# Starting the next unit's softmax earlier, other slots on TensorE, and unit 1's additions on two engines

### What is the reference?

```python
# 1. conditioned channel mix: 64 x 64 weights per batch from an 8-way softmax
att = softmax(gelu(gelu(cond @ W0 + b0) @ W1 + b1) @ W2 + b2)
mixed = einsum('boi,bih->boh', einsum('bk,koi->boi', att, weight), x) + (att @ bias_k)[:, :, None]
# 2. attention inside one token: 32 queries (d) against 32 keys (e)
q = einsum('bsD,Ddh->bsdh', mixed, Wq) + bq       # 32 "heads" h, summed away below
k, v = mixed @ Wk + bk, mixed @ Wv + bv            # 32 values each per token
p = softmax(einsum('bsdh,bse->bsde', q, k) / sqrt(32), axis=-1)
o = einsum('bsde,bse->bsd', p, v)                  # 32 values per token
x = x + repeat(o, 32 times each)                   # back to 1024
# 3. grouped convolution over the 1024 columns (9 taps, 4 groups of 16 channels)
u = conv1d(x, weight, pad=4, groups=4) + (c_weight @ cond)[..., None] + bias
# 4. linear layer with 4-bit weights
x = x + u @ (scale * (unpack(packed_weight) - zero_point)).T + bias
```

### What does the change do?

The scores, the subtraction and the exponential of tile 0 of a unit are taken out of the iteration in which that unit is attended to, and put at the end of the iteration before; `exp` of tile 1 moves in ScalarE's list. `project` goes from slots 1 and 6 to 0 and 2, `mix` from 13 to 6, `conv` and `transpose_u` one slot sooner in part, with slots of their own for d = 1. For unit 1 GpSimd adds only the three columns of each group of four that lie in one place, and VectorE adds the fourth for all groups in two operations (`add_edges`); two of its `c_low` go from VectorE to GpSimd; half of its transfers of o, and the load of unit 6's x, are issued from ScalarE's queue.

```diff
         def added(p, g):
-            return G * p + g + 1 if p < TU else TU * G + 3 * (G * (p - TU) + g + 1)
+            return G * p + g + 1 if p <= TU else 3 * G + 3 * (G * (p - 3) + g + 1)
+        def lowered(p, g):
+            return G * p + g + 1 if p < TU else G * p + g - 1
         def rows_of(v, p, g):
...
             return w_ffn[:, :, 512 * half:512 * half + 512].rearrange("p r (q e) -> p r q e", e=2)[:, :, :, nibble]
-        Z_SLOT = (1, 6)
-        CONV_SLOT = (3, 5, 8, 10)
-        UT_SLOT = (7, 9, 11, 12)
-        MIX_SLOT = 13
+        Z_SLOT = (0, 2)
+        CONV_SLOT = (3, 5, 7, 9)
+        UT_SLOT = (6, 8, 10, 12)
+        MIX_SLOT = 6
         @block.sync
...
                 if u >= 2:
-                    eng.wait_ge(s_cl, G * u)
+                    eng.wait_ge(s_cl, lowered(u - 1, G - 1))
                 eng.dma_start(xc[:, u % 2, :, :, :], xc_in[u]).then_inc(s_xc[u % 2], 16)
...
                 eng.wait_ge(s_add, added(max(a - 1, 1), G - 1))
-                for r in range(R):
+                for r in range(R if a > 1 else R // 2):
                     eng.dma_start(o_c[r * CG:(r + 1) * CG, a % 2, :, :, :].rearrange("c n g d -> c (n g) d"),
...
                     save_o(i, 0)
-                    if 2 <= i < NU - 1:
+                    save_o(i, 1)
+                    spread_o(i)
+                    if i < NU - 1:
                         load_c(i + 1)
-                    save_o(i, 1)
-                    if i == 1:
-                        load_x(6)
-                    spread_o(i)
-                    if i == 1:
-                        load_c(2)
                     if i < NXN:
...
                 eng.tensor_tensor(x4[:, :, :, 0:3], x4[:, :, :, 0:3], o.unsqueeze(3).broadcast_to([P, UB, DH, 3]), ALU.add).then_inc(s_add, 1)
+                if p == TU:
+                    return
                 eng.tensor_tensor(x4[0:64, :, :, 3], x4[0:64, :, :, 3], o[0:64], ALU.add).then_inc(s_add, 1)
...
                     add_o(p, 3)
-                    if p > TU:
-                        c_low(p, 2)
-                        c_low(p, 3)
+                    c_low(p, 2)
+                    c_low(p, 3)
                     for t in range(TU):
...
                 eng.wait_ge(s_add, added(p, g))
+                if p == TU and g == 0:
+                    eng.wait_ge(s_edge, 2)
                 if p >= TU:
...
             z_copy(4)
+            eng.dma_start(xt[:, 0, :, :], xt_in[6]).then_inc(s_x[0], 16)
+            eng.wait_ge(s_ow, 32)
+            eng.wait_ge(s_add, TU * G)
+            for r in range(R // 2, R):
+                eng.dma_start(o_c[r * CG:(r + 1) * CG, 1, :, :, :].rearrange("c n g d -> c (n g) d"),
+                              o_dram[1].rearrange("(k c) d -> c k d", c=CG)).then_inc(s_oc[1], 16)
             exp(2, 0)
-            exp(2, 1)
             z_copy(5)
...
                 c_high(p, 0)
-                c_high(p, 1)
-                if b > 1 and a < NU:
-                    exp(a, 0)
+                if b > 1:
+                    c_high(p, 1)
+                if a < NU:
+                    exp(a, 1)
+                if b == 1:
+                    c_high(p, 1)
+                if 1 < b < NU - 5:
+                    z_copy(b + 5)
                 c_high(p, 2)
                 u_copy(p, 0)
-                if b > 1 and a < NU:
-                    exp(a, 1)
                 c_high(p, 3)
                 u_copy(p, 1)
-                if 1 < b < NU - 5:
-                    z_copy(b + 5)
                 u_high(p, 0)
...
                 u_high(p, 2)
+                if b > 1 and a + 1 < NU:
+                    exp(a + 1, 0)
                 u_high(p, 3)
+                if b == 1:
+                    exp(3, 0)
         @block.vector
...
                 eng.tensor_tensor(x, copies(p, g), x, ALU.add).then_inc(s_add, 1)
+            def add_edges():
+                eng.wait_ge(s_xc[1], 16)
+                eng.wait_ge(s_oc[1], 16 * R)
+                for rows, at in ((slice(0, 64), 1), (slice(64, P), 0)):
+                    x = xc[rows, 1, :, :, at:at + P].rearrange("p n g (d j) -> p n g d j", j=4)[:, :, :, :, 3 * at]
+                    eng.tensor_tensor(x, x, o_c[rows, 1, :, :, :], ALU.add).then_inc(s_edge, 1)
             def c_low(p, g):
...
                 eng.tensor_tensor(rows_of(c_lo, p, g), rows_of(xc[:, unit_of(p) % 2, :, :, :], p, g),
-                                  rows_of(c_hi, p, g).bitcast(F32), ALU.subtract).then_inc(s_cl, 1)
+                                  rows_of(c_hi, p, g).bitcast(F32), ALU.subtract).then_inc(s_cl1, 1)
             def u_low(p, g):
...
             score(2, 1)
+            add_edges()
             subtract(2, 1)
...
             sum_exp(2, 0)
+            c_low(TU, 0)
             times_v(2, 0)
-            c_low(TU, 0)
+            c_low(TU, 1)
             sum_v(2, 0)
-            c_low(TU, 1)
             divide(2, 0)
-            sum_exp(2, 1)
-            c_low(TU, 2)
-            times_v(2, 1)
-            c_low(TU, 3)
-            sum_v(2, 1)
-            divide(2, 1)
-            for g in range(G):
-                u_low(TU, g)
+            attend(2, 1)
+            u_low(TU, 0)
+            u_low(TU, 1)
+            softmax_top(3)
+            u_low(TU, 2)
+            u_low(TU, 3)
+            score(3, 0)
+            subtract(3, 0)
             for i in range(3, NU + 2):
...
                 if a < NU:
-                    scores(a)
+                    score(a, 1)
+                    subtract(a, 1)
+                    attend(a, 0)
                 finish(TU * d, 0)
                 if a < NU:
-                    attend(a, 0)
                     attend(a, 1)
                 finish(TU * d, 1)
+                if a + 1 < NU:
+                    softmax_top(a + 1)
                 if b < NU:
                     u_low(b + 1, 0)
+                if a + 1 < NU:
+                    score(a + 1, 0)
+                if b < NU:
                     u_low(b + 1, 1)
+                if a + 1 < NU:
+                    subtract(a + 1, 0)
                 finish(TU * d + 1, 0)
...
                     eng.wait_ge(s_u, G * p + g - 1)
-                eng.wait_ge(s_cl, G * p + g + 1)
+                if p == TU and g < 2:
+                    eng.wait_ge(s_cl1, g + 1)
+                else:
+                    eng.wait_ge(s_cl, lowered(p, g))
                 n = 0
...
             transpose_u(2, 2)
+            mix(3)
             transpose_u(2, 3)
-            mix(3)
             for d in range(1, NU):
+                conv_slot, ut_slot = ((6, 8, 10, 12), (9, 11, 13, 14)) if d == 1 else (CONV_SLOT, UT_SLOT)
                 for slot in range(SLOTS):
...
                     if d + 1 < NU:
-                        if slot in UT_SLOT:
-                            transpose_u(d + 2, UT_SLOT.index(slot))
-                        if slot in CONV_SLOT:
-                            conv(d + 2, CONV_SLOT.index(slot))
+                        if slot in ut_slot:
+                            transpose_u(d + 2, ut_slot.index(slot))
+                        if slot in conv_slot:
+                            conv(d + 2, conv_slot.index(slot))
                     if d + 6 < NU and slot in Z_SLOT:
...
```

More of the change, by code:

```diff
@@ L224, in block_program @@
         s_add = sem("s_add")
+        s_edge = sem("s_edge")
         s_ch = sem("s_ch")
         s_cl = sem("s_cl")
+        s_cl1 = sem("s_cl1")
         s_conv = sem("s_conv")
```

### What does the profiler show before the change?

How to read it: one execution, slowest core, us unless ns; L and a number is a source line. 1 busy time by engine, 2 the same in 40 slices (tenths; PEclk the granted TensorE clock), 3 DMA queues, 4 the chain that set the end, 5 groups by cost and what they waited for, 6 DMA issues and landing times. The chain is left out here.

```text
span 478.3 us, 7315 instructions
## 1 busy us (share of the span) xinstructions
PE 447.9 (94%) x2505; PEld 370.7 (78%) x2505; DVE 335.9 (70%) x538; ACT 223.6 (47%) x459; POOL 341.2 (71%) x320
## 2 busy tenths in 40 slices
PE   4989996869999999999999999999997999799996
PEld 3878985658888878888888888788875877688885
DVE  2898688865694949677785949496888679783121
ACT  3467514544364545445353645464553546363520
POOL 0176507789776969698797869696987979698920
PEclk9999999979999999999999999999998999989999
DMA  8994237373825455563838364534436362606112
GB/s 277 414 397 181 93 103 274 110 269 109 254 107 163 155 138 212 120 260 110 270 98 237 136 161 147 144 130 120 172 103 189 99 193 93 181 23 195 48 44 89
DMA packets 53203, 79.11 MB, mean 165 GB/s; under 512 B 39456, under 2 KB 39584, under 8 KB 48672
## 3 DMA queue, kind: packets, MB, share of 16 engines
q1 hardware_dynamic: 53008, 78.26, 50.7%
q10 hardware_dynamic: 144, 0.13, 0.1%
HBM read 61.11 MB, written 17.27 MB: 164 GB/s over the span
## 5 line engine op out<-in xcount | busy, mean ns | idle before, releaser
L878 PE MATMUL p_f<-w_ffn,u_hi 128*128 128x512 f32 x512 | 203.8, 408 | 0.9 <-DVE u_lo L706 0.9
L878 PE MATMUL p_f<-w_ffn,u_lo 128*128 128x512 f32 x512 | 203.6, 399 | 0.0
L489 ACT ACTIVATE u_sb<-p_conv,u_bias,cols_sb 128x128 f32<-128x128 f32 x256 | 96.8, 457 | 59.3 <-PE p_conv L862 58.9
L878 PEld LDWEIGHTS p_f<-w_ffn,u_hi 128*128 128x128 f32 x512 | 97.5, 190 | 20.6 <-DVE u_lo L706 1.1
L878 PEld LDWEIGHTS p_f<-w_ffn,u_lo 128*128 128x128 f32 x512 | 97.9, 191 | 18.1
L389 POOL TENSOR_TENSOR xc<-xc,o_c 128x384 f32<-128x384 f32 x60 | 53.2, 886 | 71.5 <-DMA o_c<-o_dram 70.2
L715 DVE TENSOR_TENSOR xn<-p_f,xn 128x512 f32<-128x512 f32 x64 | 44.0, 687 | 78.3 <-PE p_f L878 78.3
L400 POOL TENSOR_TENSOR c_lo<-xc,c_hi 128x516 fp32r<-128x516 f32 (+1 forms) x64 | 78.9, 1241 | 16.4 <-ACT c_hi L481 8.1
L481 ACT ACTIVATE c_hi<-xc 128x516 fp32r<-128x516 f32 (+1 forms) x68 | 41.1, 610 | 85.4 <-POOL xc L392 81.7
L411 POOL TENSOR_TENSOR xn<-xn,bias_n 128x1024 f32<-128x1024 f32 x32 | 76.6, 2393 | 0.1
L706 DVE TENSOR_TENSOR u_lo<-p_ut,u_hi 128x512 fp32r<-128x512 f32 (+1 forms) x68 | 44.5, 657 | 37.2 <-ACT u_hi L498 37.2
(11 more groups left out here) (110 smaller groups left out, 491.9 us busy)
## 6 DMA issues: line engine op xcount, KB each, us to landing
xc<-xc_in_in SPq DMA_DIRECT2D x16, 1032.0 KB, 5.0
xt<-xt_in_in SPq DMA_DIRECT2D x16, 1024.0 KB, 8.0
xn<-xn_in_in SPq DMA_DIRECT2D x16, 1024.0 KB, 6.4
out<-xn SPq DMA_DIRECT2D x32, 512.0 KB, 6.6
o_c<-o_dram SPq DMA_DIRECT2D x120, 32.0 KB, 2.1
xn<-wq_in SPq DMA_DIRECT2D x2, 1024.0 KB, 11.6
xt<-wq_in SPq DMA_DIRECT2D x1, 1024.0 KB, 7.8
xn<-wq_in SPq DMA_DIRECT2D x2, 512.0 KB, 14.6
```

What stands on the lines that cost most here:

```text
L489: ins = eng.activation(u_sb[:, g % 2, i * P:(i + 1) * P], p_conv[g % 2][:, i * P:(i + 1) * P], ACT.Identity, bias=u_bias[:, g, bat:bat + 1 ...
L878: return mm(p_f[half][:, :], u[:, (k // TU) % 2, r, t * P:(t + 1) * P], w_ffn[:, r, 512 * half:512 * half + 512], **flags)
```

### How fast was the old version?

| | |
|---|---|
| median of three runs | 483.4 us |
| profiled execution, its own time | 480.22 us |
| its span in the trace | 478.3 us, mean granted TensorE clock 0.984 |
| TensorE matmul (PE) busy | 447.9 us, 94% |
| VectorE (DVE) busy | 335.9 us, 70% |
| GpSimd (POOL) busy | 341.2 us, 71% |
| ScalarE (ACT) busy | 223.6 us, 47% |
| DMA | 79.11 MB, mean 165 GB/s |

### Did it help?

Change in run time: -2.9%.

The changed kernel takes 469.18 us (median of six runs, 464.65 to 470.89), the kernel before 482.4 us in the same comparison. The ratio is 0.9709, 95% interval 0.9658 to 0.9759. The profiled execution is the shortest of the six, 464.65 us with a span of 462.9 us; its granted clock is 1.0 throughout. The other five have spans of 464.5 to 469.1 us at mean clocks of 0.993 to 0.98. The two spans, 478.3 and 462.9 us, thus differ by 15.4 us, the medians by 13.2 us.

A forecast was written before the change was run, and what follows sets the result against it. TensorE was taken as the bound, busy 447.9 of 478.3 us, with only waits and low clock to win: 2.0 + 4.1 + 3.4 + 6.1 + 3.6 = 19.2 us, three quarters counted, 483.4 - 14.4 = 469 us, range 462 to 478.

The forecast's parts named there:

- Late waits: From 340 to 445 us: TensorE's 6.1 us wait in two places, from late o, ended by earlier softmax; clock adds 3.6 us.
- The early wait: Unit 2's first convolution: moving from slot 3 to 6 fills its 4.07 us wait; low clock there worth another 3.4 us.
- The start: Around unit 1's convolution: half the issues on another queue and fewer GpSimd additions win up to 2.0 us.
- The discount: Three quarters of at most 19.2 us counted, 14.4 us, as some waits only move and a clock dip may return.
- The strongest way to the other side: Next unit's exponential and scores between u's high and low parts delay next linear 1 us in 14 iterations: about 484 us.

### Why was the prediction right: late o was the limit, and the waits and the low clock went?

**The main cause.** TensorE no longer waits for the low part of x + o at the first convolution of a unit: 4.07 us around 100 us and 3.55 + 2.50 us around 367 and 418 us are gone, and with them the stretches of low clock behind these waits (0.66 from 100 to 110 us, 0.94 in two stretches of 30 us, worth 3.4 + 1.8 + 1.8 us). That is 17.1 us of the kernel before; its span fell by 15.4 us, from 478.3 to 462.9, and the median from 482.4 to 469.18 us, where 469 was predicted. The late half is firm: in the profiles of the four kernels that had both the earlier softmax and the later load (the changed one and three with another part put back), 10.1 to 10.3 us were won after the last addition of unit 9. The early half is not: up to that addition the same four were ahead of the kernel before by 5.2, 4.6, 1.7 and 0.0 us, the last one with 1.1 us more of waiting, because the low clock came back near 80 to 100 us in three of them.

**Late waits: right cause, half named.** The prediction laid them on the time at which o arrives, and the end of them on the earlier softmax. The two waits of the kernel before:

```profile
367.31 0.47 PE L862 MATMUL p_conv<-c_hi,cw_hi 128*128 128x512 f32 x1 [3.55 <-POOL c_lo L400]
...
417.82 0.47 PE L862 MATMUL p_conv<-c_hi,cw_hi 128*128 128x512 f32 x1 [2.50 <-POOL c_lo L400]
```

In the changed kernel the last additions of two units lie 26.4 us apart up to unit 9 and 22 to 23 us from unit 10 on, as the iterations from there on hold no projections (1.92 us each, two of them), and only there was o late enough, before the change, to hold up TensorE. VectorE now has o of units 12 and 13 ready 11.4 and 11.7 us after the last addition three units earlier, before 15.5 and 16.0 us: about 4 us sooner, as the prediction had it. With the softmax alone put back, two waits of 5.57 us in sum and two stretches of low clock returned and the kernel took 476.6 us (before: 480.02). But the earlier softmax is not enough. The change also moved the 1,032 KB load of x for the next unit from between the two saves of o to behind the spread, which the prediction did not speak of. With the load back between the saves (and unit 2's slots and projections as before), 4.05 us of late waits returned although the softmax was early. The late waits in sum: 6.05 us before, 5.57 with the load moved and the softmax not, 4.05 with the softmax moved and the load not, none with both. Of the 10.2 us won after unit 9, 0.3 us were left with the softmax put back, and 3.4 us with the load put back. They are coupled: once o is ready sooner, its second save reaches the queue while the load ahead of it still waits for its buffer, so most of what VectorE wins is lost in SyncE's queue. A third move belongs to the softmax: `mix`, which makes q, k and v of the next unit, went from slot 13 to 6. It runs 8.9 us after the last addition of unit 9 instead of 19.5 us, and the next unit's softmax begins 11.9 us after it, so with `mix` at slot 13 it would most likely have had to wait; no run put `mix` back alone.

**The early wait: right size, wrong step.** The prediction had unit 2's convolution, moved from slot 3 to 6, fill the wait of 4.07 us with linear products. That step failed: the move was not needed. With these slots alone put back, no wait returned, and the kernel took 465.35 us (before: 480.02). Two other moves are enough together. First, both projections, 1.92 us each, now stand ahead of slot 3, before only one did. Second, the save of unit 2's o lands in 1.4 us instead of 3.3 us, as the large load is no longer issued ahead of it (transfers issued from 84 to 92 us: tile, number, KB each, us from issue to landing), before:

```profile
xc<-xc_in_in SPq DMA_DIRECT2D x1, 1032.0 KB, 4.8
o_dram<-o_sb SPq DMA_DIRECT2D x1, 16.0 KB, 3.3
```

and after:

```profile
o_dram<-o_sb SPq DMA_DIRECT2D x1, 16.0 KB, 1.4
```

That is 1.92 + 1.9 us of the 4.07. With slots, projections and load all put back, the softmax still early, the wait stood there again with 3.34 us. By themselves, in the kernel before, the later slots cut the wait to 1.62 us and the time to 477.23 us (before: 480.02); in the changed kernel they are a reserve. How the 3.8 us divide between the projections and the load was read from the traces; neither was put back alone.

The Trainium skill, page DMA: Bandwidth & Descriptors, section on queues, rings and completion order, says that an issuing engine such as SyncE has one ring on each DMA engine, and that a DMA engine consumes the descriptors of a ring in ring order. If so, a small transfer can stand behind a large one issued before it. The trace fits that: 3.3 us for 16 KB behind the load, 1.4 us without it.

**The start: the term missed.** The prediction gave unit 1's additions on two engines, and half the issues on another queue, up to 2.0 us. The waits of TensorE from 70 to 95 us went from 5.6 to 5.4 us only. GpSimd's additions ended sooner, but the two operations that VectorE took over last 2.72 us together and stand ahead of its own low part, so the first convolution of unit 1 waits 2.4 us in one piece. And the first linear product of unit 1 waits 1.8 instead of 0.9 us for the low part of u; the maximum of the next unit's softmax, which now stands between these low parts, is 0.4 us of that (1.4 us with the softmax put back), the rest is open. The first product itself starts at 92.30 us before and 92.90 us after, so of this term nothing arrived. With the additions and the issues put back, the waits were 6.5 us and the kernel took 469.94 us (before: 479.11), so the split is worth about 1 us of waiting, which the other moves take back. That kernel won 9.2 us, 4 us less than the whole change; in its profile most of the distance is low clock, and whether the split keeps the clock up stays open.

**The discount: right number, in part by luck.** Three quarters of 19.2 us, 14.4 us, were counted because waits may move and a dip of the clock may return; the share was a guess. The terms named sum to 17.1 us without the start, and the medians moved by 13.2. Part of the difference is visible as clock: the changed kernel's six runs have spans from 462.9 us at mean clock 1.0 to 469.1 us at 0.982. The start, where its waits remain, is where such a stretch appears in four of the five profiles made of its variants, between 79 and 102 us (clock 0.81 and 0.51 in a row from 90 to 100 us in one).

**The strongest way to the other side** was that scores and exponential of the next unit, between the high and low parts of u, would make TensorE late by 1 us in each of 14 iterations (469 + 14 is 483 us; it wrote 484). There is one wait for u's low part after 115 us, 0.6 us. The slack was there: before, TensorE never waited for it after 115 us, and VectorE itself waited 78.3 us in all for linear products.

### What carries over to other kernels?

When one result travels through several engines and a round trip through DRAM, look at each queue on its way: a transfer that is urgent and small should not be issued behind a large one that may itself be waiting for a buffer. Work made ready sooner on one engine is won only if the next queue lets it through; here each move without the other left only 0.3 and 3.4 us of a late gain of 10.2 us. And put one part back at a time before crediting the most visible one: the special slots for unit 2 looked like the cure of the longest wait and could be taken out at no cost that the runs show.

### What did the runs show of the hardware?

- The low clock does not follow every wait. Nearly the same wait of 2.3 to 2.4 us before unit 1's first convolution, near 80 us, stood in five of the kernels. In two of them the stretch right behind it was at full clock (the changed kernel, 80 to 90 us at 1.00). In the three others it was not: with unit 2's slots put back, 80 to 85 us had 0.68, with the other convolution slots put back 0.71, and with unit 2's slots, projections and load put back the first product took 0.77 us instead of 0.47. In the kernel before with unit 2's slots alone, a wait of 2.79 us was followed by a clock of 0.66 (365 to 370 us), one of 2.32 us by 1.00 (410 to 420 us). One profile therefore says little about gains under 4 us.
- A wait costs twice where the clock falls: the wait of 4.07 us took another 3.4 us, those of 3.55 and 2.50 us another 1.8 us each.
- A transfer of 16 KB landed after 1.4 us alone, and after 3.3, 3.8 and 4.8 us when one of 1,032 KB had been issued 1.7, 1.1 and 0.7 us ahead of it on the same queue. Where the load was 3.8 us ahead (issued at 349.51 us, the save at 353.32, before), the save again took 1.4 us.
